# Moving the high/low split of the context and the attention's row-max subtraction between engines, and the query projections between slots

### What does this kernel compute?

```python
# x: (32, 64, 128), ctx: (32, 1601, 128); 16 heads of 64
x = x + xattn(layernorm(x), ctx)          # per batch: q (64 tokens) against 1601 context rows, scores clipped to +-11
x = x + attn(layernorm(x))                # causal self-attention over 64 tokens, rotary, 4 key/value heads
x = x + ffn(layernorm(x))                 # 8 experts of 32 hidden units, top-1

def xattn(latents, context):
    lat, ctx = layernorm(latents), layernorm(context)      # with weights and biases
    q = (lat @ Wq) ; k, v = split(ctx @ Wkv)
    attn = softmax(clip(q @ k.T * 64 ** -0.5, -11, 11))
    return (attn @ v) @ Wo + bo
```

### Which lines change?

`xh_hi` is cast on ScalarE in two halves, in slots 3 (second batch) and 18 (first batch of the next pair), where VectorE did it in one piece. `xh_lo` is subtracted on VectorE in slots 4 and 19, where GpSimd did it in slots 3 and 18. The subtraction of the row maximum goes from GpSimd to VectorE, in slot 22, right behind `reduce_max`. The copy of the logits (slot 9) goes from VectorE to ScalarE. The query projections move from slots 11, 22, 23, 24 to 9, 11, 22, 23, the last of them in `bank_a`. `q_hi` and `q_lo` are stored as (batch, head, token), where they were (head, batch and token), so that the matmul reads them in one contiguous piece.

```diff
-QP_SLOTS = (11, 22, 23, 24)
-QP_BANK_A = (2,)
+QP_SLOTS = (9, 11, 22, 23)
+QP_BANK_A = (3,)
...
-        q_hi = [sb(f"q_hi{i}", [128, HEADS, PT], f32r) for i in range(2)]
+        q_hi = [sb(f"q_hi{i}", [128, 2, HEADS, TOKENS], f32r) for i in range(2)]
...
 gpsimd
-                        if it.tiles and i == 3:
-                            low_part(2 * p + 1, 1)
...
-                        if it.front and i == 22:
-                            pool.wait_ge(max_ready, r + 1)
-                            nc.gpsimd.tensor_tensor(att_heads, att_heads, att_max[:, :].unsqueeze(2).broadcast_to([128, HEADS, TOKENS]),
-                                                    ALU.subtract).then_inc(shifted, 1)
...
-                        if it.prep and i == 18:
-                            low_part(2 * n, 0)
...
 scalar
+                def high_xh(B, b):
+                    act.wait_ge(norm_ready, (B + 1) * ROUNDS)
+                    if since(B, 1):
+                        act.wait_ge(pv_done, (B - 1) * TILES)
+                    for half in (slice(0, 7), slice(7, TILES)):
+                        nc.scalar.copy(xh_hi[b][:, half, :], ctx[b][:, half, :]).then_inc(xh_hi_ready, 1)
...
+                    if it.tiles and i == 3:
+                        high_xh(2 * p + 1, 1)
+                    if it.stats0 and i == 18:
+                        high_xh(2 * n, 0)
...
                     if it.back and i == 9:
-                        act.wait_ge(logits_ready, s + 1)
+                        act.wait_ge(a_filled, it.a("ul"))
+                        nc.scalar.copy(logits[:, :], bank_a[:, 2 * PT:2 * PT + EXPERTS]).then_inc(logits_ready, 1)
...
-                        nc.scalar.copy(q_hi[1 - it.parity][:, 4 * k:4 * k + 4, :],
-                                       ps[:, :].rearrange("p (h n) -> p h n", h=4)).then_inc(q_hi_ready, 1)
+                        nc.scalar.copy(by_head(q_hi[1 - it.parity], k),
+                                       ps[:, :].rearrange("p (h b n) -> p h b n", h=4, b=2)).then_inc(q_hi_ready, 1)
...
 vector
+                def low_xh(B, b):
+                    dve.wait_ge(xh_hi_ready, 2 * B + 2)
+                    nc.vector.tensor_tensor(xh_lo[b][:, :, :], ctx[b][:, :, :], xh_hi[b][:, :, :].bitcast(f32),
+                                            ALU.subtract).then_inc(xh_lo_ready, 1)
...
-                    if it.tiles and i == 3:
-                        high_xh(2 * p + 1, 1)
+                    if it.tiles and i == 4:
+                        low_xh(2 * p + 1, 1)
...
-                    if it.stats0 and i == 18:
-                        high_xh(2 * n, 0)
+                    if it.stats0 and i == 19:
+                        low_xh(2 * n, 0)
...
                         nc.vector.reduce_max(att_max[:, :], att_heads, AX).then_inc(max_ready, 1)
+                        dve.wait_ge(max_ready, r + 1)
+                        nc.vector.tensor_tensor(att_heads, att_heads, att_max[:, :].unsqueeze(2).broadcast_to([128, HEADS, TOKENS]),
+                                                ALU.subtract).then_inc(shifted, 1)
```

More of the change, by code:

```diff
@@ L443, in perceiver_kernel @@
         xt_lo = [sb(f"xt_lo{i}", [128, TILES, 128], f32r) for i in range(2)]
-        q_hi = [sb(f"q_hi{i}", [128, HEADS, PT], f32r) for i in range(2)]
-        q_lo = [sb(f"q_lo{i}", [128, HEADS, PT], f32r) for i in range(2)]
+        q_hi = [sb(f"q_hi{i}", [128, 2, HEADS, TOKENS], f32r) for i in range(2)]
+        q_lo = [sb(f"q_lo{i}", [128, 2, HEADS, TOKENS], f32r) for i in range(2)]
         expo = [sb(f"expo{i}", [128, COLS]) for i in range(E_BUFFERS)]
@@ L575, in run, with by_head @@
             iteration(Iteration(PAIRS + 1, 1, back=True))
+        def by_head(q, k):
+            return q[:, :, 4 * k:4 * k + 4, :].rearrange("p b h n -> p h b n")
         def rotations():
@@ L639, in _ @@
             def _(pool):
[L640 to L643, removed]
                 def row_norm(k, pair, x):
@@ L747, in side @@
                                        bank_a[:, :].rearrange("p (c n) -> p c n", c=CHUNKS)).then_inc(a_drained, 1)
+                    if it.tiles and i == 3:
+                        high_xh(2 * p + 1, 1)
+                    if it.stats0 and i == 18:
+                        high_xh(2 * n, 0)
+                    if it.first and i == 0:
+                        high_xh(0, 0)
                     if it.tiles and i - 1 in XT1_SLOTS:
@@ L887, in drain @@
                         dve.wait_ge(q_hi_ready, n * 4 + k + 1)
-                        nc.vector.tensor_tensor(q_lo[1 - it.parity][:, 4 * k:4 * k + 4, :],
-                                                ps[:, :].rearrange("p (h n) -> p h n", h=4),
-                                                q_hi[1 - it.parity][:, 4 * k:4 * k + 4, :].bitcast(f32),
+                        nc.vector.tensor_tensor(by_head(q_lo[1 - it.parity], k),
+                                                ps[:, :].rearrange("p (h b n) -> p h b n", h=4, b=2),
+                                                by_head(q_hi[1 - it.parity], k).bitcast(f32),
                                                 ALU.subtract).then_inc(drained, 1)
@@ L911, in side @@
                     if it.back and i == 9:
-                        dve.wait_ge(a_filled, it.a("ul"))
-                        nc.vector.tensor_copy(logits[:, :], bank_a[:, 2 * PT:2 * PT + EXPERTS]).then_inc(logits_ready, 1)
                         dve.wait_ge(logits_ready, s + 1)
@@ L994, in iteration @@
                         if it.first and i == 0:
-                            high_xh(0, 0)
+                            low_xh(0, 0)
                             for k in range(STEPS):
@@ L1038, in scores @@
                         pe.wait_ge(exp_ready, T - 1)
-                    cols = slice(b * TOKENS, (b + 1) * TOKENS)
                     three_passes(score_ps[i % 2][0:m, :], xt_hi[b][:, t, 0:m], xt_lo[b][:, t, 0:m],
-                                 [q_hi[it.parity][:, 8 * k:8 * k + 8, cols] for k in range(2)],
-                                 [q_lo[it.parity][:, 8 * k:8 * k + 8, cols] for k in range(2)],
+                                 [q_hi[it.parity][:, b, 8 * k:8 * k + 8, :].rearrange("p h n -> p (h n)") for k in range(2)],
+                                 [q_lo[it.parity][:, b, 8 * k:8 * k + 8, :].rearrange("p h n -> p (h n)") for k in range(2)],
                                  True, True).then_inc(scores_ready, 1)
```

### What did one profiled run look like?

One profiled execution on the slowest core, in us unless ns is written; L12 is line 12 of the kernel. 1 busy time (PEld: TensorE's weight loads), 2 busy tenths in 40 slices (PEclk: granted clock), 3 DMA queues, 4 the chain that ended last, 5 costly groups with the idle time before them and its releaser, 6 DMA issues.

```text
span 1714.9 us, 25376 instructions
## 1 busy us (share of the span) xinstructions
PE 1591.0 (93%) x7924; PEld 1290.5 (75%) x7924; DVE 1389.8 (81%) x2525; ACT 1102.4 (64%) x1396; POOL 958.5 (56%) x779
## 2 busy tenths in 40 slices
PE   7899999998999989899998999989899998999974
PEld 6677787787877778787787877868787787877853
DVE  6888888888888878888788888878888888887742
ACT  4666666676666766666676666767666676667631
POOL 5455755566664565655556664565656556673222
PEclk9999999999999999999999999999999999999985
DMA  3010101001110001011001111000111001000000
GB/s 152 20 35 33 35 33 36 2 34 37 33 37 32 15 25 34 36 33 37 12 24 36 34 36 34 15 23 34 37 33 37 19 16 35 34 15 13 16 15 2
DMA packets 21423, 52.26 MB, mean 30 GB/s; under 512 B 4329, under 2 KB 12690, under 8 KB 20882
## 3 DMA queue, kind: packets, MB, share of 16 engines
q1 hardware_dynamic: 21266, 50.32, 8.7%
HBM read 49.00 MB, written 1.18 MB: 29 GB/s over the span
## 4 chain that ended last, share of the span: by engine, by line
PE 56%; DVE 16%; POOL 14%; issue 10%; ACT 3%; DVEq 0%; ACTq 0%; POOLq 0%
PE out_ps L1025 20%; PE score_ps L1025 20%; POOL ctx L273 8%; DVE p_lo L836 7%; PE bank_a L1121 4%; POOL rstd L267 2%; PE bank_a L1190 2%; PE bank_b L1077 2%; POOL att L694 2%; POOL att L669 2%; DVE expo L1010 1%; DVE xt_lo L855 1%; PE bank_b L1110 1%; PE bank_a L1182 1%; PE bank_b L1182 1%
## 5 line engine op out<-in xcount | busy, mean ns | idle before, releaser
L836 DVE TENSOR_TENSOR p_lo<-expo,p_hi 128x1024 fp32r<-128x1024 f32 (+1 forms) x416 | 607.0, 1459 | 35.8 <-ACT p_hi L733 25.1
L819 ACT ACTIVATE expo<-score_ps 128x1024 f32<-128x1024 f32 (+1 forms) x416 | 427.3, 1027 | 247.9 <-PE score_ps L1025 246.5
L733 ACT CAST p_hi<-expo 128x1024 fp32r<-128x1024 f32 (+1 forms) x416 | 433.8, 1043 | 107.0 <-DVE expo L1010 96.6
L1010 DVE TENSOR_SCALAR expo<-expo 128x1024 f32<-128x1024 f32 (+1 forms) x416 | 360.0, 865 | 144.3 <-ACT expo L819 144.3
L273 POOL TENSOR_SCALAR ctx<-ctx,neg_mean,rstd 128x127 f32<-128x127 f32 (+1 forms) x416 | 334.1, 820 | 3.9
L1025 PE MATMUL score_ps<-q_hi,xt_hi 128*128 128x512 f32 (+1 forms) x832 | 297.6, 439 | 39.8 <-DVE q_lo L888 39.8
L1025 PE MATMUL out_ps<-p_hi,xh_hi 128*128 128x512 f32 (+1 forms) x832 | 270.5, 407 | 30.0 <-DVE p_lo L836 26.9
L1025 PE MATMUL out_ps<-p_lo,xh_hi 128*128 128x512 f32 (+1 forms) x832 | 264.1, 399 | 0.0
L1025 PE MATMUL score_ps<-q_hi,xt_lo 128*128 128x512 f32 (+1 forms) x832 | 263.1, 398 | 0.0
L1025 PE MATMUL score_ps<-q_lo,xt_hi 128*128 128x512 f32 (+1 forms) x832 | 262.9, 398 | 0.0
L1025 PE MATMUL out_ps<-p_hi,xh_lo 128*128 128x512 f32 (+1 forms) x832 | 261.8, 396 | 0.0
(11 more groups left out here) (181 smaller groups left out, 1906.4 us busy)
## 6 DMA issues: line engine op xcount, KB each, us to landing
ctx<-in_ctx SPq DMA_DIRECT2D x32, 768.0 KB
shared<-recip_row SPq DMA_DIRECT2D x32, 512.0 KB, 3.5
kept_sb<-in_kept SPq DMA_DIRECT2D x1, 1412.0 KB
once_sb<-in_once SPq DMA_DIRECT2D x1, 1161.0 KB, 8.1
project_sb<-in_project SPq DMA_DIRECT2D x1, 1090.0 KB, 5.3
ctx<-in_ctx SPq DMA_DIRECT2D x32, 32.5 KB
xq<-in_x SPq DMA_DIRECT2D x16, 64.0 KB, 3.8
res<-in_x SPq DMA_DIRECT2D x16, 64.0 KB, 3.6
```

Of the source, the lines that this page charges most:

```text
L733: nc.scalar.copy(p_hi[i % P_BUFFERS][0:m, :], e_buffer(parity, i)[0:m, :]).then_inc(p_hi_ready, 1)
L819: nc.scalar.activation(e_buffer(it.parity, i)[0:m, :], score_ps[i % 2][0:m, :], ACT.Exp).then_inc(exp_ready, 1)
L836: nc.vector.tensor_tensor(p_lo[k][0:m, :], e_buffer(parity, i)[0:m, :], p_hi[k][0:m, :].bitcast(f32), ALU.subtract).then_inc(p_lo_ready, 1)
L1010: nc.vector.tensor_scalar(e, e, float(np.exp(-CLIP)), float(np.exp(CLIP)), ALU.max, ALU.min).then_inc(clipped, 1)
```

### How long did it take before?

| | before |
|---|---|
| median time | 1717.04 us |
| profiled execution: span | 1714.9 us |
| mean granted TensorE clock | 0.969 |
| TensorE busy | 1591.0 us (93%) |
| VectorE busy | 1389.8 us (81%) |
| ScalarE busy | 1102.4 us (64%) |
| GpSimd busy | 958.5 us (56%) |
| `xh_hi` cast (L863), VectorE | x32, mean 1012 ns |
| `xh_lo` subtraction (L642), GpSimd | x32, mean 4830 ns |
| `att - att_max` (L694), GpSimd | x16, mean 1925 ns |
| `reduce_max` of the attention (L967), VectorE | x16, mean 1206 ns |

### What was expected?

The prediction took TensorE, busy 93% of the span, to bound the kernel. Its terms, 38 + 18 + 15 = 71 us won, gave 1646 us, range 1628 to 1674.

### Did it help?

Change in run time: -3.1%.

| | before | after |
|---|---|---|
| median time | 1716.7 us (4 runs) | 1663.8 us (4 runs, 1659.2 to 1669.8) |
| ratio, with 95% interval | | 0.9694 (0.9672 to 0.9715) |
| profiled execution: its own time, span | span 1714.9 us | 1669.8 us, span 1668.0 us |
| mean granted TensorE clock | 0.969 | 0.978 |
| VectorE / GpSimd busy | 1389.8 / 958.5 us | 1358.4 / 762.3 us |

A forecast was written before the change was run, and what follows sets the result against it.

The forecast's parts named there:

- its two terms: At pair starts: 38 us of TensorE's waits for the last query part, and 18 us of half clock behind them.
- The row-max subtraction as the head of the chain: Pair's end: GpSimd's late subtraction holds ScalarE 4.25 us, delays the last query part, and TensorE starts 2.74 us late.
- I expect all 38 us back: Slot 0: TensorE's 14 waits for the last query part, 38.3 us in all, go entirely.
- The last projection is a slot earlier: Query projections: the earlier slot cuts the slot 0 wait a second time, within the same 38 us.
- The stretches at half clock, 18 us: After the slot 0 wait: TensorE's clock of 0.50 for 2.6 us loses 1.3 us, fourteen times; 18 us won.
- The hold-ups by GpSimd's low part, 15 us: VectorE beside GpSimd's `xh_lo`: two stalls of some 2.5 us per pair go; 15 of 21 us of `p_lo` waits won.
- VectorE's new load: VectorE per pair: 3.2 us more work against 5 us less stalling, so no fuller, though slots 18 to 22 stay crowded.
- the rival of new waits of 5 us or more in a pair: ScalarE's cast and VectorE's longer list make TensorE wait, half clock behind it; about 1730 us, slower given 0.03.
- The query layout brings nothing: Score matmuls: the new layout of the queries wins nothing, as score and output matmuls have the same pace.

### Why the prediction of 1646 us held within its range, and which of its steps missed

The prediction was 1646 us with a range of 1628 to 1674; the kernel took 1663.8 us, 53 us less than before where 71 were forecast. Two parts of the change made the gain, and the larger is the move of the row-max subtraction to VectorE. With the row-max subtraction alone on VectorE the kernel went from 1716.7 to 1679.6 us (37 us); with the context's split moved too (high part to ScalarE, low part to VectorE), and nothing else, to 1653.3 us (26 us more). The new query slots then cost some 10 us, as putting them back alone in the full change showed (1653.5 against 1663.8 us), and the query layout and the copy of the logits together moved nothing: with and without them, in the old slots, the kernel took 1653.5 and 1653.3 us.

The errors went both ways, and that is luck: the subtraction gave 37 us where its two terms counted 56, the slots took 10 where nothing was set against them, and the split gave 26 where 15 were counted. Had the split given only its 15, the time would have been about 1675 us (an estimate: 1663.8 and 11), past the upper end of the range.

- **The row-max subtraction as the head of the chain: right.** The prediction read from ScalarE's 4.25 us wait that GpSimd came late and that the last query part slipped behind it. With only that subtraction moved, TensorE's 38.3 us of waits for `q_lo` at the starts of pairs were gone; with only that put back in the full change, ScalarE stood 58.1 us in 14 waits again and the time rose to 1697.2 us. The lateness is that of the list in front of it on GpSimd (a reciprocal root of 2.9 us and eight normalisations of 7.9 us), for it was the same with the low part gone from GpSimd.
- **"I expect all 38 us back": the step that failed.** The wait itself went, but two waits that it had hidden came up near the same place. Over eight middle pairs 21.9 us for `q_lo` went, while the unattributed waits grew from nothing to 12.5 us and those for the attention's probabilities from 3.8 to 5.8 us. So 7.4 of 21.9 us were won, for 14 pairs 13 us where 38 were counted; with the subtraction alone TensorE was idle 9.7 us less in eight pairs, 17 us for 14, where 38 were counted too. The unattributed part is the jump back of the loop: with the loop written out it all but vanished and the kernel took 1653.4 us. The other part comes from GpSimd, which normalises 13 tiles before it scales the probabilities: in the pair looked at, VectorE had the row sums' reciprocal at 904.4 us, and GpSimd began the scaling at 906.4, behind its last normalisation. These 13 took 14.2 us there, where before the change they took 10.1 us, the last five of them, 2.2 us, almost wholly in a pause of VectorE that is now gone.
- **"The last projection is a slot earlier" as a second cut of the same wait: not needed, and wrong in sign.** Either cut ends the wait for `q_lo`: it was gone with the subtraction moved and the old slots kept, and also with the new slots and the subtraction back on GpSimd, where the scores waited 18.2 us for ScalarE's exponential instead. On top of the moved subtraction the new slots lost some 10 us, half a microsecond of it in each pair in longer waits of TensorE. That they took work out of slot 24, just before TensorE waits anyway, is the likely reason and was not isolated.
- **The stretches at half clock, 18 us: right.** The eight middle pairs have 10.9 us less busy time for the same 3904 matmuls, which makes 19 us for 14 pairs, and their granted clock went from 0.98 to 1.00; with the subtraction moved alone it was already 10.3 us, which makes 18. The Trainium skill, TensorE: Matmul & The Clock Gate, Part 1, tells of a gate that drops the engine from full to half rate when it was idle before; the traces agree, with 0.50 granted from 1.5 us behind the 2.74 us wait before the change.
- **The hold-ups by GpSimd's low part, 15 us: right in mechanism, too low in size.** The waits for `p_lo` fell from 21.2 to 3.8 us. With the split put back alone a clip of VectorE took 3.65 us again, those waits were 25.3 us, and the time was 1694.2 us, 30 us more; with the split moved on top of the row-max subtraction 26 us were won. Those waits had grown to 25.2 us once the wait for `q_lo` was gone, and 5.8 us of them stayed, so they explain 19 us of the 26. The rest was not isolated. The two hold-ups of a pair, in the kernel before:

```profile
1008.69 3.65 DVE L1010 TENSOR_SCALAR expo<-expo 128x1024 f32<-128x1024 f32 x1
...
1049.02 4.15 POOL L642 TENSOR_TENSOR xh_lo<-ctx,xh_hi 128x1664 fp32r<-128x1664 f32 x1 [2.74 <-DVE xh_hi L863]
...
1050.84 3.40 DVE L836 TENSOR_TENSOR p_lo<-expo,p_hi 128x1024 fp32r<-128x1024 f32 x1
```

The clip, a `tensor_scalar` that takes 0.68 us alone, ended 0.55 us after GpSimd's subtraction did (1012.34 and 1011.79 us); the `p_lo`, a subtraction of two SBUF inputs that takes 1.2 us alone, ended 1.07 us after it (1054.24 and 1053.17 us). The Trainium skill, SBUF — State Buffer, "Who interferes with whom", says that GpSimd's SBUF ports are one pair shared with VectorE, that VectorE's copies, casts and `tensor_scalar` can take the pair in a two-port mode, where the engine that issues first keeps it for its whole instruction, and that a VectorE operation with two SBUF inputs contends with GpSimd's reads. Both rows agree. One does not fit so simply: a `p_lo` that started at 1006.97, 0.83 us after the recorded start of GpSimd's subtraction, took its usual 1.21 us.

- **VectorE's new load: right.** The subtraction of the low part was put at 2.0 us and measures 1.88, the one of the row maximum at 1.2 us and measures 1.23. VectorE is 31 us less busy than before, and the rival of new waits of 5 us or more in a pair did not come.
- **The query layout brings nothing: right,** as far as the two kernels at 1653.5 and 1653.3 us show it, which differ in the copy of the logits too.

### What carries over to other kernels?

A wait that ends at a point where all engines meet is worth only the distance to the next wait at that point, so before its whole sum is counted, ask what would end last there once it is gone: here the loop's jump and GpSimd's list kept two thirds of 38 us. When an in-order engine is late with a small operation, look at what stands ahead of it in its own list before its heaviest instruction is blamed. Filler work for the bottleneck engine is cheapest just ahead of the waits that remain: here one projection moved away from them went with a loss of some 10 us.

### What did the runs show of the hardware?

- A jump back of the loop cost TensorE and VectorE some microseconds: in the kernel after, TensorE stood 1.93 and 1.12 us and VectorE 3.35 us at the jump at 1003 us, and with the loop written out no wait without a cause longer than 0.3 us was left on TensorE, and VectorE's five, 13.8 us in all, were gone. The whole kernel was 10.4 us faster, for five jumps. The Trainium skill, Advanced Engine Details and Errata, "Control Flow Timing", gives 51 to 108 ns for a branch; here the jump with all that hangs on it is some thirty times the larger of these, and the measurement decides. What in it takes the time was not tried.
- The hold-up between VectorE and GpSimd goes both ways. In the kernel with the row-max subtraction put back, eight normalisations of GpSimd took 7.88 us (0.99 us each) beside a busy VectorE, and the next five 2.22 us (0.44 us each), most of them in a 4.24 us pause of VectorE.
- The clock does not fall behind every short wait. In the kernel before it was granted at 0.50 behind waits of 2.74 us; in the kernel after it stayed at 1.00 behind waits of 1.93 and 1.12 us at 1003 us, and fell to 0.50 at 606 us behind one of 1.77 us.
